# Likeness stored by another queue, zeros written earlier, table pieces spaced anew in a four-layer graph network

## The diff under test

The store of likeness moves from SyncE's queue to ScalarE's, and is issued four tiles into the next round. SyncE writes 9 of the 13 groups of the weight matrix's zeros (1024 elements at a time from the buffer z) during the comparison, ahead of the stores of the hidden rows; the other four go out in the aggregation from chunk 30 with every second chunk, where all 13 went with every chunk from 150. Addresses are no longer interleaved with the likeness in DRAM in runs of 16 bytes, but stored as one array and loaded by GpSimd 16 columns at a time. The degrees' way through DRAM goes by ScalarE's queue, and VectorE moves the degrees ahead of the time embedding. Weighing begins in window 15 at 1 or 2 groups to a block, where it began in window 20. The pieces of the next table are loaded at other chunks.

```diff
-WZ = 150
-WS = 20
+WZ = 30
+WS = 15
+WEARLY = 9
-JG = JN + 8
-    alike = nc.dram_tensor("alike", (128, NQ, JG // 2), i32, kind="Internal").ap()
+    alike = nc.dram_tensor("alike", (128, NQ, JN // 2), i32, kind="Internal").ap()
+    w_addr = nc.dram_tensor("w_addr", (128, TC), i32, kind="Internal").ap()
 # SyncE
-        for r in range(ROUNDS):
-            keep_alike(r)
+        for G in range(WEARLY):
+            sp.dma_start(wmat[G * 128 * NBW:(G + 1) * 128 * NBW, :].rearrange("(p i) c -> p (i c)", i=NBW)
+                         .rearrange("p (k n) -> p k n", n=1024),
+                         z[:, 0:2048].bitcast(f32).unsqueeze(1).broadcast_to([128, NBW // 2, 1024])).then_inc(S.w_zeroed, 16)
         sp.wait_ge(S.w_placed, 1)
-        sp.dma_start(alike[:, :, JN // 2:JG // 2], wt1[:, :].bitcast(i32).rearrange("p (q e) -> p q e", e=4)).then_inc(S.w_placed, 16)
-        sp.wait_ge(S.deg_moved, 1)
-        sp.dma_start(deg_d, deg_s[:, :]).then_inc(S.deg_moved, 16)
-        sp.wait_ge(S.deg_moved, 17)
-        sp.dma_start(deg_r[:, :], ...).then_inc(S.deg_moved, 16)
+        sp.dma_start(w_addr, wt1[:, :].bitcast(i32)).then_inc(S.w_placed, 16)
         ...
+        sp.wait_ge(S.w_zeroed, 16 * WEARLY)
         ...
-                if WZ <= q < WZ + NGD * NBW // 2:
-                    G, i = divmod(q - WZ, NBW // 2)
+                if q >= WZ and (q - WZ) % 2 == 0 and (q - WZ) // 2 < (NGD - WEARLY) * NBW // 2:
+                    G, i = divmod((q - WZ) // 2, NBW // 2)
+                    G += WEARLY
         ...
-                if g == NGD - 1 and l < L - 1 and n >= 8 and n % 2 == 0:
-                    y_load(l + 1, (n - 8) // 2)
+                if g == NGD - 1 and l < L - 1 and n in (9, 13, 17, 21):
+                    y_load(l + 1, (n - 9) // 4)
                 if g == 0 and l > 0:
-                    if n in (1, 3):
-                        y_load(l, 9 + n // 2)
+                    if n % 2 == 0 and n <= 12:
+                        y_load(l, 4 + n // 2)
 # GpSimd
+        def places_in(k):
+            if k >= 3:
+                for s in range(4):
+                    pool.wait_ge(w_sc[s], 64 * (k - 2))
+            pool.dma_start(w_at[:, k % 3, :], w_addr[:, 16 * k:16 * k + 16]).then_inc(S.w_at_in, 16)
-        pool.wait_ge(S.w_zeroed, 16 * NGD * NBW // 2)
+        pool.wait_ge(S.w_zeroed, 16 * (WEARLY + (NGD - WEARLY) * NBW // 2))
 # ScalarE
         for t in range(TC):
-            if t % RT == RT // 2 and RT <= t < TC - RT:
+            if t % RT == 2 and RT <= t < TC - RT:
                 codes(t // RT + 1)
+            if t % RT == 4 and t >= RT:
+                keep_alike(t // RT - 1)
         ...
+        keep_alike(ROUNDS - 1)
+        act.wait_ge(S.deg_moved, 1)
+        act.dma_start(deg_d, deg_s[:, :]).then_inc(S.deg_moved, 16)
+        act.wait_ge(S.deg_moved, 17)
+        act.dma_start(deg_r[:, :], ...).then_inc(S.deg_moved, 16)
 # VectorE
-            v.tensor_copy(w_at[:, q % 4, :], alike_r[:, k, JN // 2:JG // 2]).then_inc(S.chain_dve, 1)
-                for _ in range(1 if b % 4 == 3 else 2):
+                for _ in range(1 + b % 2):
```

More of the change, by code:

```diff
@@ L70 @@
 spilled rows_in row_done transposed codes_done sums_done codes_kept ends_kept zeroed diag dot_d dot_a eqd eqa need_in need_ps
-needed nodes u_col w_placed w_zeroed w_sums apart_rows deg_oh deg_mm deg_moved sqrt_in sqrt_out dinv_ready te_s te_ps row0_ready
+needed nodes u_col w_placed w_zeroed w_at_in w_sums apart_rows deg_oh deg_mm deg_moved sqrt_in sqrt_out dinv_ready te_s te_ps row0_ready
 idx_ready z_t z_x z_m z_h z_hi z_lo
@@ L236, in layer0 @@
     Eg = keep("Eg", [RR, 2, GD], f32r)
-    alike_r = keep("alike_r", [128, 2, JG // 2], i32)
+    alike_r = keep("alike_r", [128, 2, JN // 2], i32)
     w_row0 = keep("w_row0", [128, 640])
-    w_val, w_at = keep("w_val", [128, 4, 4]), keep("w_at", [128, 4, 4], i32)
+    w_val, w_at = keep("w_val", [128, 4, 4]), keep("w_at", [128, 3, 16], i32)
     axh, axl = keep("axh", [RR, 2, H], f32r), keep("axl", [RR, 2, H], f32r)
@@ L326, in _ @@
         sp.dma_start(c_tw1[:, :], a.L0_gnn_time_w1.rearrange("o (c p) -> p (o c)", p=128)).then_inc(S.loaded, 16)
[L328 to L331, removed]
         sp.wait_ge(S.zeroed, 16 * (NGD + 2))
@@ L336, in _ @@
             sp.dma_start(ones_at, one[0:PB, 0:blocks_of(g)].unsqueeze(2)).then_inc(S.diag, 16)
-        for r in range(ROUNDS):
-            keep_alike(r)
+        for G in range(WEARLY):
+            sp.dma_start(wmat[G * 128 * NBW:(G + 1) * 128 * NBW, :].rearrange("(p i) c -> p (i c)", i=NBW)
+                         .rearrange("p (k n) -> p k n", n=1024),
+                         z[:, 0:2048].bitcast(f32).unsqueeze(1).broadcast_to([128, NBW // 2, 1024])).then_inc(S.w_zeroed, 16)
         sp.wait_ge(S.w_placed, 1)
-        sp.dma_start(alike[:, :, JN // 2:JG // 2], wt1[:, :].bitcast(i32).rearrange("p (q e) -> p q e", e=4)).then_inc(S.w_placed, 16)
-        sp.wait_ge(S.deg_moved, 1)
-        sp.dma_start(deg_d, deg_s[:, :]).then_inc(S.deg_moved, 16)
-        sp.wait_ge(S.deg_moved, 17)
-        sp.dma_start(deg_r[:, :], deg_d.rearrange("u v -> (u v)")[0:N].rearrange("(b p) -> b p", p=PB))\
-            .then_inc(S.deg_moved, 16)
+        sp.dma_start(w_addr, wt1[:, :].bitcast(i32)).then_inc(S.w_placed, 16)
         for b in range(NB):
@@ L483, in group_in @@
                            flat.rearrange("(a n) -> a n", a=1).broadcast_to([128, 640])).then_inc(jm_ld[q % 2], 16)
+        def places_in(k):
[3 more added lines that the diff above has]
+            pool.dma_start(w_at[:, k % 3, :], w_addr[:, 16 * k:16 * k + 16]).then_inc(S.w_at_in, 16)
         group_in(0)
         group_in(1)
-        pool.wait_ge(S.w_zeroed, 16 * NGD * NBW // 2)
+        places_in(0)
+        pool.wait_ge(S.w_zeroed, 16 * (WEARLY + (NGD - WEARLY) * NBW // 2))
         for q in range(NQ):
+            if q % 4 == 0:
+                pool.wait_ge(S.w_at_in, 16 * (q // 4 + 1))
+                if q + 4 < NQ:
+                    places_in(q // 4 + 1)
             for s in range(4):
@@ L491, in _ @@
                     pool.wait_ge(w_sc[s], 16 * q)
-                pool.indirect_dma_start(welem, bass.IndirectOffsetOnAxis(ap=w_at[:, q % 4, s:s + 1], axis=0),
+                pool.indirect_dma_start(welem, bass.IndirectOffsetOnAxis(ap=w_at[:, q // 4 % 3, q % 4 * 4 + s:q % 4 * 4 + s + 1], axis=0),
                                         w_val[:, q % 4, s:s + 1], None).then_inc(w_sc[s], 16)
@@ L549, in _, with keep_alike @@
         codes(1)
+        def keep_alike(r):
+            act.wait_ge(S.eqd, RT * (r + 1))
+            n = RT // 4
+            act.dma_start(alike[:, n * r:n * r + n, :], junk_d[:, r % 2, :, :].bitcast(i32)).then_inc(jm_st[r % 2], 16)
         for t in range(TC):
-            if t % RT == RT // 2 and RT <= t < TC - RT:
+            if t % RT == 2 and RT <= t < TC - RT:
                 codes(t // RT + 1)
+            if t % RT == 4 and t >= RT:
+                keep_alike(t // RT - 1)
             n = 128 * (t % 4 if t % 4 else 1)
@@ L559, in _ @@
                    accum_out=val_a[:, t:t + 1]).then_inc(S.eqa, 1)
+        keep_alike(ROUNDS - 1)
+        act.wait_ge(S.deg_moved, 1)
+        act.dma_start(deg_d, deg_s[:, :]).then_inc(S.deg_moved, 16)
+        act.wait_ge(S.deg_moved, 17)
+        act.dma_start(deg_r[:, :], deg_d.rearrange("u v -> (u v)")[0:N].rearrange("(b p) -> b p", p=PB))\
+            .then_inc(S.deg_moved, 16)
         act.wait_ge(S.te_s, 1)
@@ L1167, in _ @@
         v.memset(mdup[:, 0, 0:1], 0.0).then_inc(S.w_placed, 1)
+        dve.wait_ge(S.deg_mm, TC // 8)
+        v.tensor_scalar(deg_s[:, :], PS[0:64, 4, 0:RR], 1.0, None, ALU.add).then_inc(S.deg_moved, 1)
         dve.wait_ge(S.loaded, 16 * 7)
@@ L1175, in _ @@
         v.tensor_tensor(r_row0[0:PB, :], PS[0:PB, 5, 0:H], r_row0[0:PB, :], ALU.add).then_inc(S.row0_ready, 1)
-        dve.wait_ge(S.deg_mm, TC // 8)
-        v.tensor_scalar(deg_s[:, :], PS[0:64, 4, 0:RR], 1.0, None, ALU.add).then_inc(S.deg_moved, 1)
         dve.wait_ge(S.nodes, 1)
@@ L1337, in weigh @@
                     dve.wait_ge(w_sc[s], 16 * (q - 3))
-            v.tensor_copy(w_at[:, q % 4, :], alike_r[:, k, JN // 2:JG // 2]).then_inc(S.chain_dve, 1)
-            chained[0] += 1
             for s in range(4):
```

## The computation

```python
N, E, D, H, L = 6250, 100000, 128, 256, 4
te = silu(t[:, None] @ time_w1 + time_b1) @ time_w2 + time_b2
h = x @ in_w + in_b + te
src = concatenate([edge_index[0], arange(N)]); dst = concatenate([edge_index[1], arange(N)])
deg = segment_sum(ones, dst, N); dinv = 1 / sqrt(deg)
norm = (dinv[src] * dinv[dst])[:, None]
for i in range(4):
    h = h + segment_sum((h @ gcn_w[i])[src] * norm, dst, N) + gcn_b[i]
    r = silu(ln(h @ res_w1[i] + res_b1[i], res_g1[i], res_be1[i]))
    h = h + ln(r @ res_w2[i] + res_b2[i], res_g2[i], res_be2[i])
x = layernorm(x + silu(h @ out_w1 + out_b1) @ out_w2 + out_b2)
# the second network sums with the edges' weights
x = layernorm(x + segment_sum((x @ W + b)[src] * edge_weight[:, None], dst, N))
```

## Baseline

| what | value |
|---|---|
| median of three runs | 6722.1 us |
| profiled execution, its own time | 6734.77 us |
| its span in the profile | 6733.0 us |
| TensorE busy | 5636.4 us, 84% |
| VectorE, ScalarE, GpSimd busy | 45%, 40%, 41% |
| mean granted TensorE clock | 0.926 of full speed |
| DMA moved | 1329.65 MB, mean 197 GB/s |

### One profiled run, no edit

How to read it: one execution, slowest core, us unless ns; L and a number is a source line. 1 busy time by engine, 2 the same in 40 slices (tenths; PEclk the granted TensorE clock), 3 DMA queues, 4 the chain that set the end, 5 groups by cost and what they waited for, 6 DMA issues and landing times. The chain is left out here.

```text
span 6733.0 us, 97299 instructions
## 1 busy us (share of the span) xinstructions
PE 5636.4 (84%) x27325; PEld 4353.6 (65%) x27354; DVE 3057.8 (45%) x11258; ACT 2726.3 (40%) x5299; POOL 2791.3 (41%) x3046
## 2 busy tenths in 40 slices
PE   1188869998789998799996999969999777777698
PEld 1022848877677777688775888845445666666576
DVE  6199624443234466366663566543002333333444
ACT  1199035544345554355553555521002222222465
POOL 2166766650000055265553566100001777777232
PEclk9599579999799999899997999979999999999899
DMA  8955254699999778777778677556997111111266
GB/s 344 312 191 200 6 98 140 183 313 319 313 316 331 254 220 233 200 216 219 213 223 218 199 207 210 147 127 211 309 311 244 52 52 52 52 52 52 75 252 231
DMA packets 668545, 1329.65 MB, mean 197 GB/s; under 512 B 145408, under 2 KB 263355, under 8 KB 638147
## 3 DMA queue, kind: packets, MB, share of 16 engines
q1 hardware_dynamic: 501465, 1055.74, 48.8%
q0 software_dynamic: 108896, 192.06, 10.7%
q10 hardware_dynamic: 57786, 77.15, 3.8%
HBM read 902.31 MB, written 423.51 MB: 197 GB/s over the span
## 5 line engine op out<-in xcount | busy, mean ns | idle before, releaser
L908 PE MATMUL PSL<-ringf,Y 125*128 125x500 f32 (+1 forms) x10400 | 2674.2, 402 | 197.1 <-ACT ringf L650 189.3
L908 PEld LDWEIGHTS PSL<-ringf,Y 125*128 125x128 f32 x10400 | 1925.8, 195 | 535.0 <-ACT ringf L650 211.8
L650 ACT CAST ringf<-ring 125x1000 fp32r<-125x1000 f16 (+1 forms) x1300 | 1254.3, 994 | 688.6 <-DMA ring<-cmat 605.5
L492 POOL DMA_INDIRECT wmat<-w_val,w_at x784 | 796.9, 1016 | 1709.8 <-DVE alike_r L1343 1471.8
L464 POOL DMA_INDIRECT cmat<-cnt,idx x784 | 779.5, 994 | 453.5 <-DMA cmat<-cnt,idx 222.6
L1663 POOL DMA_INDIRECT G_late<-table_d,idx_ring_late x832 | 791.9, 952 | 257.7 <-issue 228.3
L1938 PE MATMUL PS<-HR_late,slots_late 125*128 x1664 | 386.1, 314 | 236.0 <-DMA G_late<-table_d,idx_ring_late 223.2
L2185 DVE TENSOR_TENSOR HR_late<-PS,HR_late 125x128 f32 x832 | 242.4, 291 | 672.6 <-PE PS L1948 481.8
L1257 DVE TENSOR_TENSOR ts<-PSL,r_b 125x256 f32<-125x256 f32 x200 | 85.0, 425 | 916.5 <-PE PSL L844 916.5
L1938 PEld LDWEIGHTS PS<-HR_late,slots_late 125*128 125x128 f32 x1664 | 251.7, 191 | 346.0 <-issue 340.9
L502 ACT ACTIVATE junk_a<-PSL,one 128x128 bf16<-128x128 f32 (+2 forms) x784 | 340.2, 474 | 254.9 <-PE PSL L757 253.7
(11 more groups left out here) (390 smaller groups left out, 8147.6 us busy)
## 6 DMA issues: line engine op xcount, KB each, us to landing
ring<-cmat SPq DMA_DIRECT2D x1300, 256.0 KB
wmat<-nought SPq DMA_DIRECT2D x338, 512.0 KB
A_late<-wmat SPq DMA_DIRECT2D x85, 1024.0 KB
HR_late<-wmat SPq DMA_DIRECT2D x84, 1024.0 KB, 4.9
cmat<-z SPq DMA_DIRECT2D x13, 6400.0 KB, 48.8
ring_late<-cmat SPq DMA_DIRECT2D x65, 1280.0 KB
alike_r<-alike POOLq DMA_DIRECT2D x196, 354.0 KB, 4.7
alike<-junk_d SPq DMA_DIRECT2D x28, 2464.0 KB, 9.4
```

The costliest lines, as they stand in the source:

```text
L492: pool.indirect_dma_start(welem, bass.IndirectOffsetOnAxis(ap=w_at[:, q % 4, s:s + 1], axis=0), w_val[:, q % 4, s:s + 1], None).then_inc(w ...
L650: nc.scalar.copy(ringf[0:PB, q % RINGF, :, 0:width(W)], ring[0:PB, q % RING, :, 0:width(W)])\
L908: ins = nc.tensor.matmul(PS[:, 2 * (W % 2) + half, 0:width(W)], Y[0:PB, st, piece, half * 128:half * 128 + 128], ringf[0:PB, q % RINGF, st ...
```

## Timing with the edit

Faster: a run takes 2.6% less time than it did.

| what | kernel before | changed kernel |
|---|---|---|
| median | 6725.5 us (6715.64 to 6730.94, 4 runs) | 6546.38 us (6541.76 to 6559.07, 4 runs) |
| ratio, 95% interval | | 0.9741 (0.9729 to 0.9752) |
| profiled execution, span | 6733.0 us | 6543.6 us |
| last hidden row of the first network | 4452.4 us | 4272.0 us |

In the profiled executions the last hidden row comes 180 us earlier and the span is 189 us shorter, so nearly the whole gain lies in the first network.

The account below looks back on a forecast made before the run. Before the aggregation VectorE's comparison, with its 140.9 us wait, was taken to bound the kernel, and in layer 0 the DMA engines. The sum was 6722 - 85 - 45 + 50 = 6642 us, range 6560 to 6735 us.

Parts of the forecast that it names:

- 85 us back from zeros that leave the aggregation: Layer 0: nine thirteenths of the clearing leave the aggregation; about 100 us charged to clearing, 85 us expected back.
- 45 us from wider spacing of table pieces: Layer ends: pieces of the table further apart may return 15 us at each of three boundaries, 45 us.
- 50 us lost by a later start: Ahead of the aggregation: early zeros exceed free DMA time by 64 us, cheaper addresses return a little; 50 us later taken.
- VectorE's wait of 140.9 us: Comparison before the aggregation: VectorE waits once, as the first store stands behind the clearing of the counts; removed, 140.9 us.
- hardly shorten anything: Before the aggregation: first hidden rows' stores stand behind the early zeros in SyncE's queue, so removing 140.9 us gains hardly anything.
- 64 us past the old start of aggregation: Ahead of the aggregation: zeros need 362 us of all engines, some 298 us are free; the excess is 64 us.
- The room: Ahead of the aggregation: free DMA share 0.48 of 300 us and 0.60 of 257 us, some 298 us.
- The rate: Early zeros ahead of the aggregation: 122.7 MB at 312 GB/s per 0.92 share take 362 us of all engines.

## Looking back

### Why the forecast had the direction right and the size wrong

The forecast was 6642 us: 85 us back from zeros that leave the aggregation, 45 us from wider spacing of table pieces, 50 us lost by a later start. The kernel took 6546 us, and the parts of the gain are not those of the sum. That the direction came out right is in part luck: 85 of the 130 us of forecast gain weren't found, and the largest gain is one that the forecast had struck out.

**Main cause: the store of likeness no longer stands behind the clearing of the counts in SyncE's program.** The forecast saw VectorE's wait of 140.9 us go, and then struck it out, since the hidden rows' stores would stand behind the early zeros: the 140.9 us "hardly shorten anything", and the aggregation would even start 50 us later. This is the step that failed. With this move alone on the old kernel, aggregation began 92 us earlier and the time fell from 6709.67 to 6628.27 us (ratio 0.9873). With the store put back in SyncE's queue in the changed kernel, the time rose to 6643.16 us, 103 us above it. About half of the 179 us is this.

The mechanism that the forecast set against it does exist: in the changed kernel the hidden rows stop for 109.8 us behind the zeros, and with all zeros put back into the aggregation the first chunk was loaded at 785.5 us instead of some 902 us. But the forecast let the zeros end 64 us past the old start of aggregation near 957 us, and the first hidden row's store came out behind them at 810.7 us. The first chunk was loaded at 901.2 us instead of 946.9 us, 46 us earlier where 50 us later was forecast. Two numbers of the forecast were off:

- The room. The forecast read the free share of the DMA engines off the old kernel, 0.48 from 400 to 700 us, when the likeness went out. The move takes the likeness out of the zeros' way: its store starts at 160.2 us, beside the clearing of the counts, instead of 303.9 us. In the kernel with no early zeros the same 300 us have a share of 0.30, so 0.70 was free: an estimated 66 us more of full engines in these 300 us. The addresses in runs of 16 bytes, which in the old kernel took 40.9 us to land while TensorE waited 39.1 us for the degrees behind them, are gone as well.
- The rate. The forecast took 339 GB/s for a full share, scaled from a stretch with 312 GB/s at a share of 0.92. From 600 to 700 us, when the zeros were nearly alone, the engines carried 378 GB/s at a share of 1.00, and from 200 to 300 us, with likeness and clearing, 417 GB/s. At 378 GB/s the 122.7 MB of early zeros would take an estimated 325 us of all engines instead of 362 us. The Trainium skill, "DMA: Bandwidth & Descriptors", section "Specifications", gives 435 GB/s as the ceiling of the fabric, and this trace stays below it.

The same page of the Trainium skill, in its section "Issuing engines are not separate DMA queues", says that transfers begun on several engines save only the time to begin them, "which is usually small relative to the DMA itself". For bandwidth this fits: the stores now share the engines with the clearing of the counts, which ends later for it (the first count scatter starts at 441.7 us instead of 307.9 us). For the time the measurement decides, and it differs: the other issuer saved 81 us, as SyncE's program waits for the clearing before it comes to the store.

**Zeros out of the aggregation: 85 us forecast, none found.** That zeros slow the windows was right: 272 matmuls in 100 us against 340. But the same bytes ahead of the aggregation delay its start, and a second limit that the forecast didn't look at, the 784 scatters by which GpSimd fills the matrix of counts, evens it out: each window of layer 0 needs its share of them. In the changed kernel SyncE waits 103.7 us for them, and the line of aggregation falls to 239 to 263 matmuls in 100 us at DMA shares of 0.39 to 0.60. With all zeros back in the aggregation from chunk 150, and weighing back at window 20, the kernel took 6603.72 us (ratio to the kernel before 0.9831); with weighing alone put back it took 6602.58 us (0.9833). With all zeros in the aggregation from chunk 30, weighing as in the changed kernel, it took 6552.92 us (0.9759 against 0.9741, a difference within the uncertainty).

**Weighing: left out of the sum, worth about 62 us.** The forecast named the new start and pace of weighing nowhere. With window 20 and 2, 2, 2, 1 groups to four blocks put back, the kernel took 6602.58 us (ratio 0.9833). At the quicker pace VectorE waits for weights that haven't landed, and TensorE waits for VectorE: 979 matmuls in 300 us of the third layer against 1017. The smaller pace needs the earlier start: 196 groups have to be weighed, and the 126 blocks from window 20 on would take only 189 at 1.5 to a block. So the zeros must end before window 15; for the time, nothing more was found that their earlier place is needed for, and chunk 30 is early enough. Start and pace were put back together, so their shares of the 62 us stay open.

**Table pieces: 45 us forecast, 40 us found.** With the old spacing put back the kernel took 6578.26 us (ratio 0.9800). Here the sign and the place were right: at the end of the second layer 96 matmuls passed in 50 us with the old spacing and 148 with the new. The 15 us to a boundary were not worked out from anything, so that the size fits so well is in part luck.

Store 81 us, weighing 62 us and pieces 40 us make 183 us, beside 179 us measured. The parts were taken from runs with an uncertainty of some 15 us each, and two of them by undoing. With the store taken by undoing too (103 us) they would make 205 us, so the agreement is no proof that nothing else moves.

**Addresses and degrees: an earlier start, and no time found.** Their new ways were not tried by themselves, but two kernels differ up to the start of aggregation in them alone: the old kernel with the store moved, and the changed kernel with all zeros back in the aggregation and the old weighing. The second loads its first chunk at 785.5 us against 854.4 us. VectorE waits 12.4 us for the store of likeness against 58.6 us, where the likeness lies in DRAM without gaps, and the addresses land in 2.4 us against 34.8 us, with the degrees no longer behind them. Yet the two ratios, 0.9831 and 0.9873, are only 28 us apart, which is no more than the pieces' new spacing is worth. The lead of 69 us doesn't last: SyncE waits 84.4 us for count scatters in the second kernel and 4.2 us in the first.

### What to carry to other kernels

Look at what a transfer waits for in its issuer's program, not only at how busy the engines are: a store that stands behind a wait for a long clearing can move to another queue at the price of the bandwidth that it takes there. When bulk work is moved off one stage, follow the next limit of that stage (here the scatters) before booking the gain; a start that comes earlier is worth only what that limit leaves of it. And side work on an in-order engine is best spread evenly over the blocks, with its operands landed, since its waits become waits of the main chain.

### What the runs showed of the hardware

A DMA share near 1 stands for quite different rates here: 342 GB/s at 0.99 (1600 to 1700 us, with all zeros in the aggregation from chunk 150), 380 GB/s at 1.00 (500 to 800 us of the changed kernel) and 417 GB/s at 1.01 (its 200 to 300 us, likeness and clearing together). From 1500 to 1600 us of the changed kernel, when no zeros are left beside the count scatters and the chunks, it was 114 GB/s at 0.39, which would be 292 GB/s at a full share. The rate of one mixture can't be carried to another. The furthest off are short runs: in the kernel before, the store of 0.4 MB of addresses in runs of 16 bytes took 40.9 us to land, and from 820 to 870 us the engines moved 9 GB/s at a share above 1. Stored as one array, the same addresses landed in 2.4 us in the kernel with all zeros in the aggregation from chunk 150.
